# B and C rows of a selective scan spread over the partitions straight from SBUF instead of through DRAM

## The diff under test

The store in DRAM and the semaphore `bc_saved` are gone. ScalarE writes a group's 32 rows into one of two halves of `bc_rows`; before group g is written there, the steps of group g - 2, which used the same half, are done. Each step issues two transfers, one for its B row and one for its C row, whose source is one SBUF partition read 128 times, and the semaphores of the ring count 32 for a pair.

```diff
--- before.py
+++ after.py
@@ -114,7 +114,7 @@
         self.eng.wait_ge(self.sem, self.base + self.n)
 
 
-def sandwich(nc, a, out, bc_dram):
+def sandwich(nc, a, out):
     with ExitStack() as ctx:
         def sb(name, shape, dt=F32):
             return ctx.enter_context(nc.sbuf_tensor(name, shape, dt))
@@ -194,7 +194,7 @@
         t_rstd, t_bias = sb("t_rstd", [P, NG, GT]), sb("t_bias", [P, NG, GT])
 
 
-        bc_sb = sb("bc_sb", [2 * NS, G])
+        bc_rows = sb("bc_rows", [2 * NS, 2, G])
         bc_ring = sb("bc_ring", [P, RING_A, 2, G])
         delta2, dx2 = sb("delta", [P, 2, G]), sb("dx", [P, 2, G])
         soft = sb("soft", [P, G])
@@ -375,7 +375,7 @@
         zlog_ready = sem("zlog_ready")
         delta_ready = sem("delta_ready")
         dx_ready = sem("dx_ready")
-        bc_ready, bc_saved = sem("bc_ready"), sem("bc_saved")
+        bc_ready = sem("bc_ready")
         bc_in = [sem(f"bc_in{r}") for r in range(RING_A)]
         bc_late_in = [sem(f"bc_late_in{r}") for r in range(RING_B)]
         decay_ready = sem("decay_ready")
@@ -444,9 +444,9 @@
 
         def wait_bc(eng, j):
             if j < EARLY:
-                eng.wait_ge(bc_in[j % RING_A], 16 * (j // RING_A + 1))
+                eng.wait_ge(bc_in[j % RING_A], 32 * (j // RING_A + 1))
             else:
-                eng.wait_ge(bc_late_in[(j - EARLY) % RING_B], 16 * ((j - EARLY) // RING_B + 1))
+                eng.wait_ge(bc_late_in[(j - EARLY) % RING_B], 32 * ((j - EARLY) // RING_B + 1))
 
         block = ctx.enter_context(nc.Block())
         x_dram = a["x"].rearrange("(t p) d -> p t d", p=P)
@@ -495,27 +495,21 @@
                 sp.dma_start(dst[DK:P], src[0:DK, :, 1, :]).then_inc(q_alt_in[odd], 16)
                 sp.dma_start(dst[0:DK], src[DK:P, :, 0, :]).then_inc(q_alt_in[odd], 16)
 
-            def save_bc(g):
-
+            def spread(j):
+
+                g, n = j // NS, j % NS
                 sp.wait_ge(bc_ready, g + 1)
-                sp.dma_start(bc_dram[g], bc_sb[:]).then_inc(bc_saved, 16)
-
-            def spread(j):
-
-                g, n = j // NS, j % NS
-                sp.wait_ge(bc_saved, 16 * (g + 1))
                 old = j - RING_A if j < EARLY else j - RING_B
                 if old >= (0 if j < EARLY else EARLY):
                     wait_drive(sp, old)
                     sp.wait_ge(hc_done, old + 1)
-                src = bc_dram[g].rearrange("(c n) t -> n c t", c=2)[n:n + 1].rearrange("a c t -> (a c) t")
                 done = bc_in[j % RING_A] if j < EARLY else bc_late_in[(j - EARLY) % RING_B]
-                sp.dma_start(bc_of(j), src.partition_broadcast(P)).then_inc(done, 16)
+                for c in range(2):
+                    row = bc_rows[c * NS + n:c * NS + n + 1, g % 2, :]
+                    sp.dma_start(bc_of(j)[:, c], row.unsqueeze(1).to_broadcast([1, P, G])).then_inc(done, 16)
 
             for s in range(NT):
                 other_halves(s)
-                if s in PREPARE_IN:
-                    save_bc(PREPARE_IN[s])
                 for j in STEPS.get(s + 1, []):
                     spread(j)
             for j in STEPS[NT + 1]:
@@ -524,7 +518,6 @@
             sp.wait_ge(filled[bank_of("y")], USES[NT, "y"])
             for j in range(EARLY, (NG - 1) * NS):
                 spread(j)
-            save_bc(NG - 1)
             for j in range((NG - 1) * NS, NSTEP):
                 spread(j)
 
@@ -1152,9 +1145,10 @@
 
             def bc_copy(g):
                 act.wait_ge(bc_filled, g + 1)
-                if g:
-                    act.wait_ge(bc_saved, 16 * g)
-                act.activation(bc_sb[:], bank[MISC][0:2 * NS, :], ACT.Copy).then_inc(bc_ready, 1)
+                if g >= 2:
+
+                    act.wait_ge(hc_done, (g - 1) * NS)
+                act.activation(bc_rows[:, g % 2, :], bank[MISC][0:2 * NS, :], ACT.Copy).then_inc(bc_ready, 1)
 
             def softplus_terms(g):
                 act.wait_ge(z_filled, g + 1)
@@ -1869,7 +1863,6 @@
     aps = {k[:-5]: nc.dram_tensor(k, v.shape, mybir.dt.from_np(v.dtype), kind="ExternalInput").ap()
            for k, v in arrays.items()}
     out = nc.dram_tensor("out_dram", (1, T, D), F32, kind="ExternalOutput").ap()
-    bc = nc.dram_tensor("bc_rows", (NG, 2 * NS, G), F32).ap()
-    sandwich(nc, aps, out, bc)
+    sandwich(nc, aps, out)
     r = run(nc, [arrays], core_ids=[0])
     return r.results[0]["out_dram"]
```

More of the change, by code:

```diff
@@ L496, in other_halves @@
                 sp.dma_start(dst[0:DK], src[DK:P, :, 0, :]).then_inc(q_alt_in[odd], 16)
-            def save_bc(g):
-                sp.wait_ge(bc_ready, g + 1)
-                sp.dma_start(bc_dram[g], bc_sb[:]).then_inc(bc_saved, 16)
             def spread(j):
                 g, n = j // NS, j % NS
-                sp.wait_ge(bc_saved, 16 * (g + 1))
+                sp.wait_ge(bc_ready, g + 1)
                 old = j - RING_A if j < EARLY else j - RING_B
```

## The computation

```python
delta = jax.nn.softplus(x @ W_delta)
B_sel = x @ W_B
C_sel = x @ W_C
A = -jnp.exp(A_log)

def step(h, inp):
    d_t, x_t, b_t, c_t = inp
    decay = jnp.exp(d_t[:, :, None] * A)
    h = h * decay + (d_t * x_t)[:, :, None] * b_t[:, None, :]
    y = jnp.einsum('bdn,bn->bd', h, c_t)
    return (h, y)
```

## Baseline

| | |
|---|---|
| time, median of 3 | 780.61 us (779.39 to 781.4) |
| profiled execution, its own time | 778.07 us |
| its span | 776.3 us |
| busy: PE / PEld / DVE / ACT / POOL | 642.4 / 540.8 / 508.1 / 302.9 / 299.7 us |
| mean granted TensorE clock | 0.906 |
| DMA queue q1 | 34,852 packets, 47.73 MB, 21.8% of 16 engines' span |
| HBM read / written | 42.21 MB / 1.31 MB |

### Its profile

How to read it: one execution, slowest core, us unless ns; L and a number is a source line. 1 busy time by engine, 2 the same in 40 slices (tenths; PEclk the granted TensorE clock), 3 DMA queues, 4 the chain that set the end, 5 groups by cost and what they waited for, 6 DMA issues and landing times. The chain is left out here.

```text
span 776.3 us, 16258 instructions
## 1 busy us (share of the span) xinstructions
PE 642.4 (83%) x6464; PEld 540.8 (70%) x6464; DVE 508.1 (65%) x1168; ACT 302.9 (39%) x586; POOL 299.7 (39%) x271
## 2 busy tenths in 40 slices
PE   4999998998999899979998996995699236544994
PEld 3889987897898788858987885884588001333773
DVE  6345554556467855767876658576555979576896
ACT  3443433233555522355554222552222233453451
POOL 2022221001367710156675003478400689231764
PEclk9999999999999999979999998997699559655998
DMA  9300000000344300033434000254400084001000
GB/s 323 98 16 16 15 16 1 1 1 15 87 124 112 109 28 1 2 79 89 124 101 106 1 1 31 76 116 114 160 1 1 4 277 155 0 1 55 1 27 28
DMA packets 34927, 48.77 MB, mean 63 GB/s; under 512 B 3746, under 2 KB 16420, under 8 KB 34468
## 3 DMA queue, kind: packets, MB, share of 16 engines
q1 hardware_dynamic: 34852, 47.73, 21.8%
HBM read 42.21 MB, written 1.31 MB: 56 GB/s over the span
## 5 line engine op out<-in xcount | busy, mean ns | idle before, releaser
L1177 ACT ACTIVATE arena<-bank 128x512 f32<-128x512 f32 x222 | 124.0, 594 | 109.2 <-PE bank L760 41.7
L1571 DVE TENSOR_TENSOR arena<-bank,arena 128x512 f32<-128x512 f32 x80 | 55.3, 692 | 69.9 <-ACT arena L1240 69.8
L1240 ACT ACTIVATE arena<-bank 128x512 f32<-128x512 f32 x80 | 47.8, 598 | 131.1 <-PE bank L972 131.1
L1591 DVE TENSOR_TENSOR arena<-bank,mask 128x512 f32<-128x512 f32 x128 | 79.4, 681 | 15.4 <-PE bank L817 14.5
L574 POOL TENSOR_TENSOR r_rstd<-r_var,neg_half 128x4 f32<-128x4 f32 x12 | 12.8, 1070 | 171.5 <-DVE r_var L1402 171.1
L951 PEld LDWEIGHTS bank<-w2T,arena 128*128 128x128 f32 x640 | 76.9, 191 | 2.8
L951 PE MATMUL bank<-w2T,arena 128*128 128x128 f32 x640 | 77.2, 275 | 0.0
L970 PE MATMUL bank<-arena_r,weights_r 128*128 128x512 f32 x160 | 68.7, 429 | 8.1 <-DVE arena_r L1491 5.1
L1139 ACT ACTIVATE bank<-delta,negA 128x512 f32<-128x512 f32 x64 | 43.9, 690 | 74.2 <-DVE hs L1467 39.8
L615 POOL TENSOR_TENSOR hc<-hs,bc_ring 128x512 f32<-128x512 f32 x39 | 49.9, 1280 | 58.6 <-DVE hs L1467 58.6
L1601 DVE TENSOR_TENSOR arena<-bank,arena 128x512 f32<-128x512 f32 x28 | 19.3, 690 | 73.6 <-PE bank L774 73.6
(11 more groups left out here) (196 smaller groups left out, 1391.9 us busy)
## 6 DMA issues: line engine op xcount, KB each, us to landing
bc_ring<-bc_rows SPq DMA_DIRECT2D x42, 512.0 KB, 4.9
arena<-bc_rows SPq DMA_DIRECT2D x22, 512.0 KB, 9.1
arena<-arena SPq DMA_DIRECT2D x32, 128.0 KB, 4.9
x<-x_dram SPq DMA_DIRECT2D x4, 256.0 KB, 7.4
weights<-w1T_dram SPq DMA_DIRECT2D x1, 1024.0 KB, 6.2
weights<-w3T_dram SPq DMA_DIRECT2D x1, 1024.0 KB, 8.5
w2T<-w2T_dram SPq DMA_DIRECT2D x1, 1024.0 KB, 10.7
arena<-W_dram SPq DMA_DIRECT2D x4, 256.0 KB, 3.0
```

Source lines behind the costliest of these rows:

```text
L1177: act.activation(dst, bank[bank_of(job)][:], ACT.Copy).then_inc(drained[bank_of(job)], 1)
L1240: act.activation(sil[:, m, :], bank[2 * m][:], ACT.Silu).then_inc(sil_ready, 1)
L1571: dve.tensor_tensor(hid[:, i % 2, m, :], bank[2 * m + 1][:], sil[:, m, :], ALU.mult)\
L1591: dve.tensor_tensor(dst, bank[bank_of(job)][:], mask[:], ALU.mult)\
```

## A guess before measuring

Row reads from one SBUF partition, 21 us a step, were taken to bound the scan: 196 + 882 + 462 + 117 = 1,657 us, plus some 40 for waits, minus about 100 for overlap: 1,600 us, 8 in 10 between 1,120 and 1,900.

## Measured

The kernel now needs 43.6% more time.

| | before | changed |
|---|---|---|
| time, median of 4 | 781.0 us (779.39 to 782.58) | 1,122.39 us (1,117.16 to 1,123.85) |
| span of the profiled execution | 776.3 us | 1,119.9 us |
| mean granted TensorE clock | 0.906 | 0.784 |

The changed kernel takes 1.436 times as long, 95% interval 1.430 to 1.442.

A forecast was written before the change was run, and what follows sets the result against it.

The forecast's parts named there:

- That one partition would feed no more than one engine's share: Scan steps' row reads: one SBUF partition gives 25 GB/s, so 10.5 us a row and 21 us a step.
- the nearest row: Trace before the change: fastest slice 401 GB/s, 25 GB/s per engine; no row shows a transfer from one partition.
- That B and C overlap only a little: B and C row transfers of a step, lying in different partitions, overlap a little and take back about 100 us.
- The term of 64 x 21 = 1,344 us: All scan steps at 21 us each: 42 x 21 = 882 us plus 22 x 21 = 462 us.
- The lower end of the range: With much overlap, 12 us a step, the sum gives 1,081 + 40 us; the range starts at 1,120 us.
- That a sum of transfers gives the time: Whole kernel: 196 us before the first spread + 882 + 462 + 117 us after the scans = 1,657 us.
- the 40 us that it added for waits between groups: Between groups of scan steps: waits add some 40 us to the sum of 1,657 us.
- the missing one for q: Shared transfer queue: transfers of q queue behind the row transfers; no size was given.
- The prediction's threshold: Steps from 196 to 540 us have 8.2 us each; 21 us is above that, so the ring of three can't hide it.
- That removing the store could save 3.5 us: Last stage: removes the store and at most the 3.5 us VectorE waits for rows that came through DRAM.
- That one partition might feed all engines as DRAM does: Rival on row reads: transfers stay near 4.9 us, only 3.5 us go, 777 us; faster was given 0.12.

## Review

### Why the prediction was right in its direction and wrong in its size

**Main cause of the measured outcome.** Reading a row 128 times from one SBUF partition is limited to 27.2 GB/s at its source. With both rows of a step read from the same partition, a step of 524,288 bytes took 19.3 us (about 18 us in the mean, as every fourth was shorter) and the kernel 1,560.23 us; in the changed kernel B and C rows lie in different places, are read side by side, and a step takes 9.55 us (54.9 GB/s). Through DRAM such rows moved at up to 401 GB/s, and a step took 1.80 us in the last group. The 343.6 us of span that were added lie where these rows are waited for: about 220 us beside attention and about 125 us in the last 16 steps (bounds of the stretches rounded), where the stretch between them took 3 us less and the tail 1 us more.

**That one partition would feed no more than one engine's share, 25 GB/s and 10.5 us a row.** Right as a size: 27.2 GB/s, 9.6 us. The reason given, an engine's share, was only a bound from the nearest row, and it does not hold: in the changed kernel the 16 DMA engines were busy 83% of the last 16 steps in the mean, so it was not one engine that worked. The source sets the rate: with B through DRAM and C from SBUF it went to about 100 GB/s while the DRAM row moved and back to 27 to 29 with the SBUF row alone, and a step still took 9.3 us. The limit is shared by neighbours: with the rows of a step in partitions 2n and 2n + 1 the kernel took 1,508.05 us. It is shared by partitions p and p + 32, too: with each row made in several copies and its two halves read from two of them, the kernel took 1,223.17 us with the copies 32 partitions apart and 993.56 us with them 64 apart. The Trainium skill, "SBUF — State Buffer", section Door 1, puts partitions 0 to 3 and 32 to 35 on one port and 64 to 67 on another, and gives 27.6 GB/s for partitions 0 to 3; by that map the neighbours and the copies at 32 share a source and the copies at 64 do not, as measured, and the trace agrees with 27 to 28 GB/s. The port itself is not visible in any run, and why the copies at 32 were slower even than two sources would give (12.27 us a step against 9.55) stays open.

**That B and C overlap only a little and give back about 100 us.** This is the step that failed. The sum charged 21 us a step, both rows in series, and took back only 100 us for the overlap. The rows ran fully side by side, 9.55 us a step in the last group, since row n and row 16 + n always lie in different runs of four partitions. The term of 64 x 21 = 1,344 us was more than twice too large for the transfers (64 x 9.55 = 611 us). The kernel with both rows in one partition is the case that the prediction had priced: 1,560.23 us, near the 1,600 forecast, though with about 18 us a step and not 21. The lower end of the range assumed 12 us a step and reached 1,120 us. That the measured 1,122.39 us lies just above it is luck: the step was shorter than 12 us, and time that the sum did not have, told next, made up for it.

**That a sum of transfers gives the time.** With the right 9.55 us the same sum would have been 196 + 611 + 117 = 924 us, nearly 200 us too low, and the 40 us that it added for waits between groups do not fill that. An attention slot with four steps took 46.4 us, not 4 x 9.55 = 38: the q transfers go through the same queue, and their issues took about 5 us each instead of 0.6. The prediction named them but gave them no term; at 8 us a slot they come to some 85 us over the 42 early steps, an estimate. Twice beside attention an expert group runs and no scan step: there GpSimd's products of dx and B start 48 us apart (351.6 to 399.6 us and 579.7 to 627.7 us), with the DMA rate down to 1 GB/s, and the ring of three can't use the time to fetch ahead. Together these come near the 570 us of the early steps, for which the rows alone would need 42 x 9.55 = 401; the other 22 steps took 236 us (765 to 1,001) against 210. The failed size here is the term for waits between groups, 40 us, and the missing one for q. So the two errors, the overlap and the missing time, were in opposite directions, and the overlap was the larger. The prediction's threshold, that transfers under 8.2 us a step are hidden, was a mean that includes the expert groups; within slots the kernel before has 5.3 us a step and in its last group 1.80. So the kernel that read from copies 64 partitions apart, four sources to a step and 8.54 us a step in the last group, still took 993.56 us.

**That removing the store could save 3.5 us.** Beside the point, as forecast: the first product of dx and B in the last group waited 12.90 us for its row in the changed kernel where it had waited 0.23.

**That one partition might feed all engines as DRAM does (777 us, the way to the other side).** Ruled out by the changed kernel itself (1,122.39 us; a row landed after 15.7 us at the median, and never under 10.6), and by the kernel that read both rows from one partition (1,560.23 us).

### What to carry to other kernels

Before routing a broadcast through a shorter path, price the source, not only the bytes and the destination: a partition broadcast reads one place 128 times, and here the detour through DRAM was several times faster: a store that landed in 1.6 us and then up to 401 GB/s, against 27 from one SBUF partition. If rows must be spread from SBUF, put the ones that are wanted together where they do not share a source (16 or 64 partitions apart here; not in one run of four and not 32 apart), copy them to more places, and alternate sources in short transfers; the best such layout still took 875.77 us against 780. And when two transfers are in the sum, ask whether they share a source before adding or overlapping them: that choice was worth 438 us here (1,560 against 1,122).

### What the runs showed that was not expected

- Turns matter: with four sources at 27 GB/s each, transfers of 128 KB, both of B before both of C, moved 61 GB/s, and transfers of 64 KB, B and C alternating, 83 GB/s at twice the number of issues.
- Halving transfers between p and p + 32 was slower than whole rows from p (1,223 against 1,122 us), though the sources in use are the same two. The reason stays open.
- SyncE's issues lengthen when transfers are slow: 0.37 us before, 3.65 us at the median in the changed kernel and up to 8.4, and about 5 us for transfers of other data queued behind. An issue that is long in a trace can be the sign of slow transfers ahead of it.
- The chain of waits showed most of the wait for rows as "issue" (8 us of every 9.6 us step), not as DMA. The idle time in front of the drive had to be read together with the rate and the landings.
- The granted clock went to 0.50, the lower level of 1.2 GHz, through the last 16 steps, where TensorE was busy 31.70 of 166 us, against 0.76 before with 19.99 of 41 us. It cost little there: a matmul over a step's product took 1,131 ns in the mean instead of 708, but TensorE had waited 133.7 us for GpSimd before these matmuls.
